# A two-layer macaron transformer on eight cores: the attention loop in periods of four heads, and the softmax division and output projection done group by group

## The diff under test

The loop becomes three periods of four heads with a head and a tail of its own. Row-maximum scores come in pairs of heads, two row groups alternating. The fillers of the loop and the tail are gone (their counts are constants, all 0 now); those of the projections ahead of it and of the next stage's start stay. A group's values get a PSUM place each, and those of the last group are issued head by head, between other work. The way over token order is gone: VectorE takes the reciprocal of a whole group as it lies (128x256, of which the rows with denominators matter), a matmul with a constant selector spreads it over the head's rows, VectorE multiplies, and the projection is a sum over groups with the rows of the output weights placed accordingly (`wos`, filled by 8 further DMAs). Half of the evacuation of k moves from VectorE to ScalarE.

```diff
-AHEAD = 7
 MAX_OF = 2
 PT_RING = 8
-MAXIMA_T = (5, 9, 13, 16)
 WARM_QK = (9, 5)
-VALUES = (1, 2)
-TOKENS = 2
-WARM_FIRST = (2, 1)
-WARM_BOTH = ((2, 1), (1, 0))
-WARM_LAST = ((1, 0, 0, 1), (1, 0, 0, 0))
+WARM_MAX = ((0, 0, 0), (0, 0, 0))
+WARM_GROUP = (0, 0)
...
-        rden = sb("rden", [P, T, HEADS])
-        on, onp, oTd = z, xn, xT
+        recs = [m[:, :, :].rearrange("p t d -> p (t d)") for m in (z, xn)]
+        sel = sb("sel", [P, P])
+        wos = sb("wos", [P, 2, GROUPS, P])
...
-        B_BANKS, PV = (4, 5), 6
+        B_BANKS = (4, 5)
+        PV = (ps[:, 6, 0:SEQ], ps[:, 6, SEQ:PAIR], ps[:, 2, 0:SEQ], ps[:, 3, 0:SEQ])
...
+            sp.wait_ge(sem("wos_zero"), 1)
+            for layer, m in enumerate((M_O, M_O1)):
+                of_heads = a["attention"][:, m * P:(m + 1) * P].rearrange("(g j d) c -> j d g c", j=PER_GROUP, d=HD)
+                for j in range(PER_GROUP):
+                    sp.dma_start(wos[j * LANE:j * LANE + HD, layer, :, :], of_heads[j]).then_inc(sem("wos_in"), 16)
...
+            pool.memset(wos[:, :, :, :], 0.0).then_inc(sem("wos_zero"), 1)
+            link(pool.memset(sel[:, :], 0.0))
+            pool.affine_select(out=sel[:, :].rearrange("p (j r) -> p j r", r=LANE), in_=sel[:, :].rearrange("p (j r) -> p j r", r=LANE),
+                               compare_op=ALU.not_equal, fill=1.0, base=-HD, pattern=[[-LANE, PER_GROUP], [0, LANE]], channel_multiplier=1)
             pool.memset(mxs[:, :, :, :, :].bitcast(F32), 0.0)
-            link(pool.memset(v2[:, :, :, :], 0.0))
-            pool.memset(v2[:, :, :, HD:HD + 1], 1.0)
+            pool.memset(v2[:, :, :, :], 1.0)
...
+                act.wait_ge(*done(ph, "stack", 4))
+                act.activation(ks[:, 2:4, :], ps[:, 5, :].rearrange("p (g s) -> p g s", g=2), ACT.Identity,
+                               bias=cols[:, LESS_MAX:LESS_MAX + 1]).then_inc(signal(ph, "ks_late"), 1)
 
                 def heads_T(g):
                     act.wait_ge(*done(ph, "pv", g + 1))
-                    act.activation(oT[:, g, :], ps[:, PV, half(g % 2)], ACT.Copy).then_inc(signal(ph, "oT"), 1)
-
+                    if g == GROUPS - 1:
+                        act.wait_ge(*done(ph, "rec", g + 1))
+                    act.activation(oT[:, g, :], PV[g], ACT.Copy).then_inc(signal(ph, "oT"), 1)
+
+                evacuate = {2 * PER_GROUP: 0, 3 * PER_GROUP: 1, 3 * PER_GROUP + 2: 2}
                 width_s = PAIR if layer == 0 else SEQ + P
                 for hd in range(HEADS):
-                    g, j = divmod(hd, PER_GROUP)
                     act.wait_ge(*done(ph, "b", hd + 1))
                     if hd >= PT_RING:
                         act.wait_ge(*done(ph, "pv", (hd - PT_RING) // PER_GROUP + 1))
                     act.activation(pt[:, hd % PT_RING, 0:width_s], ps[:, B_BANKS[hd % 2], 0:width_s], ACT.Exp,
                                    scale=SCALE).then_inc(signal(ph, "exp"), 1)
-                    if j == VALUES[-1] and g >= 1:
-                        heads_T(g - 1)
+                    if hd in evacuate:
+                        heads_T(evacuate[hd])
                 heads_T(GROUPS - 1)
-                act.wait_ge(*done(ph, "oTd_ps", 1))
-                act.activation(oTd[:, :], ps[:, 2, 0:SEQ], ACT.Copy).then_inc(signal(ph, "oTd"), 1)
...
+                dve.wait_ge(*done(ph, "stack", 2))
+                dve.tensor_scalar(ks[:, 0:2, :], ps[:, 3, :].rearrange("p (g s) -> p g s", g=2),
+                                  cols[:, LESS_MAX:LESS_MAX + 1], None, ALU.add).then_inc(signal(ph, "ks"), 1)
...
-                def divide(of, places_there):
-
-                    dve.wait_ge(*done(ph, places_there, 1))
-                    heads = ps[:, 0:2, :].rearrange("p t (h r) -> p t h r", r=LANE)[:, :, of, :]
-                    flat = slice(of.start * HD, of.stop * HD)
-                    link(dve.reciprocal(rden[:, :, of], heads[:, :, :, HD]))
-                    ins = dve.tensor_tensor(on[:, :, flat].rearrange("p t (h d) -> p t h d", d=HD), heads[:, :, :, 0:HD],
-                                            rden[:, :, of, None].broadcast_to([P, T, of.stop - of.start, HD]), ALU.mult)
+                for g in range(GROUPS):
+                    rec = recs[g % 2]
+                    if g < GROUPS - 1:
+                        dve.wait_ge(*done(ph, "oT", g + 1))
+                        link(dve.reciprocal(rec, oT[:, g, :]))
+                    else:
+                        dve.wait_ge(*done(ph, "pv", g + 1))
+                        link(dve.reciprocal(rec, PV[g]))
+                    dve.tensor_scalar(rec, rec, 0.0, BIG, ALU.max, ALU.min).then_inc(signal(ph, "rec"), 1)
+                    dve.wait_ge(*done(ph, "oT", g + 1))
+                    dve.wait_ge(*done(ph, "bc", g + 1))
                     if layer == 0:
 
-                        link(ins)
-                        link(dve.tensor_scalar(onp[:, :, flat], on[:, :, flat], 0.0, None, ALU.max))
-                        ins = dve.scalar_tensor_tensor(out=on[:, :, flat], in0=on[:, :, flat], scalar=0.0, in1=onp[:, :, flat],
-                                                       op0=ALU.min, op1=ALU.add)
+                        ins = dve.scalar_tensor_tensor(out=oT[:, g, :], in0=oT[:, g, :], scalar=-BIG, in1=ps[:, g % 2, 0:SEQ],
+                                                       op0=ALU.max, op1=ALU.mult)
+                    else:
+                        ins = dve.tensor_tensor(oT[:, g, :], oT[:, g, :], ps[:, g % 2, 0:SEQ], ALU.mult)
                     ins.then_inc(signal(ph, "on"), 1)
-
-                divide(slice(0, HEADS - PER_GROUP), "on_ps_first")
-                divide(slice(HEADS - PER_GROUP, HEADS), "on_ps")
                 dve.wait_ge(*done(ph, "y", 1))
                 dve.wait_ge(*done(ph, "xb", 1))
-                dve.tensor_tensor(x[:, :, :], ps[:, 3, 0:SEQ].rearrange("p (t d) -> p t d", d=P), xb[:, :, :],
+                dve.tensor_tensor(x[:, :, :], ps[:, TP, 0:SEQ].rearrange("p (t d) -> p t d", d=P), xb[:, :, :],
...
+                def pair_for_max(p):
+
+                    if p == 0:
+                        pe.wait_ge(*done(ph, "qs", 1))
+                        pe.wait_ge(*done(ph, "ks", 1))
+                        if layer == 1:
+                            pe.wait_ge(sem("masks"), 1)
+                    if p == HEADS // MAX_OF // 2:
+                        pe.wait_ge(*done(ph, "qs", 2))
+                        pe.wait_ge(*done(ph, "ks_late", 1))
+                    if p >= 2:
+                        pe.wait_ge(*done(ph, "max", p - 1))
+                    heads = range(p * MAX_OF, (p + 1) * MAX_OF)
+                    if layer == 1:
+                        for hd in heads:
+                            mask(hd % 4, P, 0)
+                    for n in range(T):
+                        for hd in heads:
+                            ins = score_for_max(hd, n if layer == 0 else 1 - n)
+                    ins.then_inc(signal(ph, "a"), 1)
...
+                def scores(hd, fill=0):
+
+                    g, j = divmod(hd, PER_GROUP)
+                    if hd == 0:
+                        pe.wait_ge(*done(ph, "qs", 2))
+                        pe.wait_ge(*done(ph, "ks_late", 1))
+                    if j == 0:
+                        pe.wait_ge(*done(ph, "less_max", g + 1))
+                    if hd >= 2:
+                        pe.wait_ge(*done(ph, "exp", hd - 1))
+                    keep_warm(fill, B_BANKS[hd % 2])
+                    if layer == 1:
+                        mask(B_BANKS[hd % 2], 0, 1)
+                    for kt in range(T):
+                        ins = score(hd, kt)
+                    ins.then_inc(signal(ph, "b"), 1)
+
+                def value(hd, kt):
+                    g, j = divmod(hd, PER_GROUP)
+                    first = 0 if layer == 0 else kt * P
+                    at = kt * SEQ if layer == 0 else P * (1 - kt)
+                    return pe.matmul(PV[g][j * LANE:(j + 1) * LANE, first:SEQ], v2[:, kt, hd, :], pt[:, hd % PT_RING, at:at + SEQ - first],
+                                     start=kt == 0, stop=kt == T - 1)
+
                 def values(g, kt):
 
                     if kt == 0:
                         pe.wait_ge(*done(ph, "exp", (g + 1) * PER_GROUP))
                         if g == 0:
                             pe.wait_ge(*done(ph, "v", 1))
+                        elif g == 1:
+                            pe.wait_ge(*done(ph, "oT", 1))
                         else:
-                            pe.wait_ge(*done(ph, "oT", g))
-                    first = 0 if layer == 0 else kt * P
-                    at = kt * SEQ if layer == 0 else P * (1 - kt)
+                            pe.wait_ge(*done(ph, "max", HEADS // MAX_OF))
                     for j in range(PER_GROUP):
-                        hd = g * PER_GROUP + j
-                        p = pt[:, hd % PT_RING, at:at + SEQ - first]
-                        to = slice((g % 2) * SEQ + first, (g % 2 + 1) * SEQ)
```

(143 more changed lines are left out.)

## What the kernel has to compute

```python
def attn0(x, Wqkv, bqkv, Wout, bout):       # x: 256 tokens x 128, 16 heads of 8
    q, k, v = split_heads(x @ Wqkv + bqkv)  # layer 0: q and k with rope
    q, k = rope(q), rope(k)
    attn = softmax(q @ k.T * 8 ** -0.5)     # layer 1: the same with a causal mask, no rope
    return (attn @ v).merge_heads() @ Wout + bout

x = x + 0.5 * ffn0(layernorm(x))            # mixture of 8 experts, top 2, hidden 512
x = x + attn0(layernorm(x))
x = x + 0.5 * ffn0(layernorm(x))
x = x + 0.5 * ffn1(layernorm(x))            # mixture of 8 swiglu experts, top 2, hidden 256
x = x + attn1(layernorm(x))
x = x + 0.5 * ffn1(layernorm(x))
```

## The kernel as it stood

| | us |
|---|---|
| time, median of 3 runs | 224.98 (224.75 to 224.98) |
| profiled execution, its own time | 222.96 |
| its span, slowest core | 220.8 (cores 215.7 to 220.8) |
| PE busy | 205.6 (93%) |
| DVE busy | 109.8 (50%) |
| ACT busy | 96.2 (44%) |
| attention a0, first row-maximum scores to the sum in x | about 50.5 to 87.2 |
| attention a1, the same | about 158.7 to 192.6 |

### Its profile

One profiled execution on the slowest core, in us unless ns is written; L12 is line 12 of the kernel. 1 busy time (PEld: TensorE's weight loads), 2 busy tenths in 40 slices (PEclk: granted clock), 3 DMA queues, 4 the chain that ended last, 5 costly groups with the idle time before them and its releaser, 6 DMA issues.

```text
span 220.8 us, 3742 instructions; the slowest of 8 cores (215.7 to 220.8 us)
## 1 busy us (share of the span) xinstructions
PE 205.6 (93%) x1437; PEld 152.6 (69%) x1437; DVE 109.8 (50%) x349; ACT 96.2 (44%) x198; POOL 12.7 (6%) x29
## 2 busy tenths in 40 slices
PE   7899999899987989999999699998999799899994
PEld 2699998375433444799998389994745444479994
DVE  3733433877763023622445865656567601265644
ACT  4766775421354423667674332244305442353230
POOL 2008004010000000012000000000100000000000
PEclk9999999999997557999999999999999965699999
DMA  5999994000000000000000000000000000000000
GB/s 110 216 318 278 280 327 160 0 0 3 0 0 0 3 0 0 0 3 1 0 3 0 0 0 4 0 3 1 0 0 3 0 0 3 0 0 3 0 0 24
DMA packets 6144, 9.63 MB, mean 44 GB/s; under 512 B 864, under 2 KB 2544, under 8 KB 6128
## 3 DMA queue, kind: packets, MB, share of 16 engines
q1 hardware_dynamic: 6128, 9.41, 14.9%
HBM read 9.28 MB, written 0.13 MB: 43 GB/s over the span
## 4 chain that ended last, share of the span: by engine, by line
PE 84%; DVE 10%; issue 2%; ACT 2%; DMA 1%; DVEq 0%
PE ps L710 16%; PE ps L786 13%; PE ps L701 8%; PE ps L705 8%; PE ps L702 8%; PE ps L826 7%; PE ps L942 5%; DVE mx L651 3%; PE ps L888 2%; PE ps L891 2%; PE ps L951 2%; PE ps L921 2%; PE ps L896 2%; PE ps L924 2%; PE ps L716 1%
## 5 line engine op out<-in xcount | busy, mean ns | idle before, releaser
L710 PE MATMUL ps<-idle 128*128 128x512 bf16 x173 | 51.5, 419 | 7.1 <-DVE x L561 2.3
L701 PE MATMUL ps<-xh,wh 128*128 128x256 f32 x138 | 42.5, 308 | 0.0
L702 PE MATMUL ps<-xh,wl 128*128 128x256 f32 x138 | 38.9, 282 | 0.0
L705 PE MATMUL ps<-xl,wh 128*128 128x256 f32 x138 | 38.9, 282 | 0.0
L710 PEld LDWEIGHTS ps<-idle 128*128 128x128 bf16 x173 | 17.0, 105 | 25.2 <-issue 4.9
L379 ACT ACTIVATE arena<-ps,cols 128x256 f32<-128x256 f32 x64 | 26.5, 469 | 15.2 <-PE ps L705 14.9
L786 PE MATMUL ps<-wd,arena 128*128 128x128 f32 x256 | 33.0, 274 | 0.0
L428 ACT ACTIVATE arena<-ps 128x512 f32<-128x512 f32 (+1 forms) x32 | 17.1, 543 | 35.4 <-PE ps L924 18.3
L786 PEld LDWEIGHTS ps<-wd,arena 128*128 128x128 f32 x256 | 30.9, 191 | 0.0
L701 PEld LDWEIGHTS ps<-xh,wh 128*128 128x128 f32 x138 | 26.3, 190 | 0.1
L702 PEld LDWEIGHTS ps<-xh,wl 128*128 128x128 f32 x138 | 26.4, 191 | 0.0
(11 more groups left out here) (117 smaller groups left out, 234.6 us busy)
## 6 DMA issues: line engine op xcount, KB each, us to landing
up_raw<-in_w SPq DMA_DIRECT2D x3, 768.0 KB, 10.1
wd<-in_w SPq DMA_DIRECT2D x8, 256.0 KB, 8.2
up_raw<-in_w SPq DMA_DIRECT2D x7, 256.0 KB, 8.1
wd<-in_w SPq DMA_DIRECT2D x3, 384.0 KB, 13.9
aw<-in_attention SPq DMA_DIRECT2D x1, 640.0 KB, 12.6
rows<-in_rows SPq DMA_DIRECT2D x1, 384.0 KB, 11.5
up_raw<-in_w SPq DMA_DIRECT2D x1, 320.0 KB, 4.5
rope<-in_rope SPq DMA_DIRECT2D x1, 256.0 KB, 12.7
```

The source lines that it names most:

```text
L701: pe.matmul(dst, whi, src_h, start=start, stop=False)
L702: pe.matmul(dst, wlo, src_h, start=False, stop=False)
L705: return pe.matmul(dst, whi, src_l, start=False, stop=stop)
L710: pe.matmul(ps[:, bank, :], idle[:, 0:P], idle[:, :], start=True, stop=True)
```

## Expected

Both attentions were taken as bound first by TensorE's handshake with VectorE's row maxima, then by TensorE alone. -3 us per attention, -6 for two, and +0.5 for the next stage's fillers gave 219.5 us, range 210 to 229.5.

## On the chip

The edit cost 7.5% of the run time.

| | before | after |
|---|---|---|
| time, median | 224.87 us (224.63 to 224.98) | 241.97 us (241.16 to 242.18) |
| ratio | 1 | 1.0754 (95% interval 1.0711 to 1.0797) |
| profiled execution, its span | 220.8 us | 240.4 us (cores 235.1 to 240.4) |
| PE busy | 205.6 us | 219.8 us (91%) |
| DVE busy | 109.8 us | 124.0 us (52%) |

The change made the kernel 7.5% slower, 17 us. (The median of before has one run more in it than the 224.98 us above.) The spans of the two profiled executions differ by 19.6 us; the profiled execution of before was quicker than the timed ones (222.96 us against 224.63 to 224.98). The first fence is from part 2 of the page of after, 40 slices of 6.0 us: the granted clock.

A forecast was written before the change was run, and what follows sets the result against it.

The forecast's parts named there:

- The tail: End of each attention: added products, projections, head-by-head values and reciprocals put it at 9.5 us from 7.5, +2.
- The last group's values head by head: In the tail: values taking 1.93 us for sixteen overlapping pieces would overlap less when issued by head; no separate price.
- The rival: Loop and tail: without fillers the clock falls early, adding 2 to 3 us per attention, about 230 us; slower 0.36.
- The reciprocals: In the tail: four of about 1.75 us, 7 us of new VectorE work in idle time, only the last on the path.
- The clock: Granted clock in the attentions: the main sum's only clock term was +0.5 us, for the next stage's fillers.
- The loop: Attention before the tail: maxima part 19.0 to 17 us, -2; saturated part without fillers and transposes about -3.
- The next stage's start: Behind the attentions: the next stage's fillers may start at the low clock, +0.5 us in all.

## Afterwards

### Why the prediction was wrong

(a0 and a1 are the two attention stages; spans and stretches are of the profiled executions.)

The main cause of the slowdown, 224.87 to 241.97 us, is the work of the new tail. With the new loop kept and only the tail put back as before, its fillers too, the kernel took 225.03 us, as long as before (ratio 0.9994, 0.9954 to 1.0034). With that old tail and without its fillers it took 227.92 us (ratio 1.0171), so the tail's own work costs 5.8% or 13 us, in a program whose loops run mostly at half clock, and the fillers that went with the old tail the other 4 us, most of it through the clock at the start of the next stages (3.81 to 6.31 us, and 3.77 to 4.87).

- **The tail, forecast as +2 us an attention, was +7.5 and +7.6 (7.5 to 15.0 us, and 6.6 to 14.2).** This is the step that failed. It went into the sum with its parts named, but no price for most of them:
  - The last group's values head by head. Said was "they overlap less"; in fact they did not overlap: at half clock four pieces of one head took 1.92 us, as sixteen pieces of four heads had (1.93 us). In a0 the four heads took 6.0 us, two of them at half clock and two at full, 4 us more than before, which is already twice the +2 us of the whole tail. The rival named "up to four times 1.93 us", but its 2 to 3 us an attention had no room for the 5.8 us that this would add. Issuing them together again brought the ratio from 1.0754 to 1.0578, 4 us for both attentions. The Trainium skill, TensorEngine Tiling (Array Packing), Key Properties, says that different tiles can execute in parallel; the trace agrees for pieces of different heads, which write different 32-partition blocks (sixteen in 1.93 us), and pieces of the same head, which write the same block, stand one behind another (four in 1.92 us).
  - The reciprocals. Their size was right: 1.75 us was estimated from two small ones at 6.2 ns an element, and 1744 to 1750 ns were measured. Their place was right in a0 and wrong in a1: the prediction put the last of four on the path. The chain that ended last has just that one in a0's tail, behind 9 us of TensorE's products, but two in a1's, from 201.31 and from 204.65 us. What the sum left out is what hangs on one: VectorE works them off one after another with a clamp, a selector product and a multiplication between them, so a0's tail needs 5.2 us from the start of the last reciprocal to the sum in x (85.22 to 90.38 us). With the values together two and three stood on the path. Replaced then by copies (0.28 to 0.42 us each, division left out), the ratio went from 1.0578 to 1.0187: 8.8 us for the two attentions, the clock's gain at the next stages' start in it. The reciprocals were not replaced with the values still head by head, so 4 and 8.8 us are prices in this order and not shares of the change's own tail. The Trainium skill, VectorE: DVE Perf Modes, First, the fixed hardware budget, calls the reciprocal an iterative divide with a repeat count of 8; here the measured factor to a copy of 128x256 in SBUF was 1.75 to 0.28 us, about 6.
  - With both taken away the time was 227.79 us, level with the old tail without fillers (227.92 us), but the tails were still 1.9 and 1.4 us longer than the old ones, counted from the last exponential, though part of each ran at full clock and the old ones at half; the next starts, 2.5 and 1.1 us shorter by the clock, made up for it. What the selector products and four projections cost was not measured by itself.
- **The clock, forecast to behave about as before, fell at 54 us instead of 69.** TensorE worked 1.95 of the 4 us from 50 to 54. The forecast named this as the strongest way to the other side and priced it at 2 to 3 us an attention, 230 us in all. The fall came true (not that the clock stays low beyond the tail: in a0 it was back from about 81.5 to 88 us). Its size in the loops was about right on a1 (27.3 to 31.9 us; the old order without fillers took the same 31.7), but a0's loop still became shorter (29.0 to 25.3 us), since there the fillers that went had been 8.6 us of TensorE's time; its idle time in that loop did not shrink (2.9 us before, 4.0 after). The 230 us fell short by 12 because that sum, too, had the tail without the price of its values and its chain, and the next stages without theirs.
- **The loop, forecast as -5 us an attention, was -3.7 and +4.6.** At half clock the periods of four heads are worth nothing that can be told: the new loop and the old one, both without fillers and with the old tail, took 1.0171 and 1.0134 of the time before. With the clock held they may be worth more: on one core that kept it, with a few fillers back in the loop, the loops took 19.8 and 22.2 us (0.6 us more in a0 when counted to the last exponential), where the kernel before, which loses the clock in the last third, took 29.0 and 27.3. How much of that is the order and how much the clock was not separated.
- **The next stage's start, forecast as +0.5 us in all, was +2.3 us twice.** Its transposes stand behind 12 fillers, which took 2.76 us at full clock and 5.07 us at half. TensorE had won the clock back at about 81.5 us and lost it again at 88, after waiting for the last reciprocal (busy 0.62 of 2 us from 86 to 88).
- **Was it the clock, then?** Partly, and not first. The kernel before without its fillers in loop and tail took 228.63 us (ratio 1.0134), 3 us of the 17. When a few fillers were put back in the change's loops alone, one core kept the clock in both attentions, and there the new tails still took 11.7 and 11.3 us against 7.5 and 6.6. That core's span of 217.3 us (mean clock 0.984) also says what a held clock would make of the change: about what the kernel before has on its own best core, 215.7 us at 0.960. So the two causes do not add up: with the clock held in the loops, the new tail's cost is hidden by what the loops gain. The chip's time did not get there (238.69 us, that of a core which lost the clock), and a kernel that holds the clock on all eight cores was not tried.

### What to carry to other kernels

Price a tail as a chain, step by step with each hand-over, before counting what it saves in instructions: the division by group saved transposes, but put 128x256 reciprocals (1.75 us each) one behind another where small ones of 8 and 24 elements a partition (0.21 and 0.31 us) had been. Products that use a quarter of TensorE's columns are cheap only side by side: issuing them as soon as each input is there made the last group of a0 three times as long (1.93 to 6.0 us), and four times at the same clock. Fillers in waits should be judged by what runs behind them: with the fillers of the old tail that tail was under 1 us longer, and the kernel was 4 us shorter, most of it at the start of the next stages.

### What the runs showed of the hardware

A TensorE that is busy without a gap can stay at half clock for long: 27.01 of 27.01 us busy at a granted clock of 0.50, in the loop of a1 (the kernel with the last values together and copies for the reciprocals). The products there have 32 rows or 32 columns, beside masks, a few transposes and one selector product. Why the clock stays low was not tested. In the kernel before, too, TensorE was busy 10.14 of 10.20 us at 0.50.

With some fillers back in the change's loop the clock became a matter of the single core: in one execution of one program it was 0.984 on average on one core and 0.891 on another, with spans of 217.3 and 235.0 us. In four of its six executions at least one core reached 0.984, in none did all eight reach it, and the time of the chip, that of its slowest core, stayed between 234.4 and 239.0 us.
